# Experts' up product: 192 input rows taken as 128 rows and two 64-row halves instead of 96 and 96

**Profiler page.** How to read it: one execution, slowest core, us unless ns; L and a number is a source line. 1 busy time by engine, 2 the same in 40 slices (tenths; PEclk the granted TensorE clock), 3 DMA queues, 4 the chain that set the end, 5 groups by cost and what they waited for, 6 DMA issues and landing times. The chain is left out here.

```text
span 3512.1 us, 45024 instructions
## 1 busy us (share of the span) xinstructions
PE 2845.4 (81%) x12060; PEld 1612.5 (46%) x12061; DVE 2009.4 (57%) x3188; ACT 1398.5 (40%) x2445; POOL 1997.7 (57%) x1133
## 2 busy tenths in 40 slices
PE   4679999847877887787878787878766669999998
PEld 3557777611222221222212221222125669999998
DVE  2212332249789878888898888888847721111111
ACT  1212222235555555455545454455423323333332
POOL 5401111137788877887779777877857733333333
PEclk8869999958888888888888888888875589999999
DMA  4300000023213321223213221222213367776675
GB/s 118 94 14 14 13 13 13 10 78 111 94 49 102 102 92 62 98 90 102 84 66 102 93 99 48 98 95 81 76 50 109 103 159 162 162 162 163 163 164 117
DMA packets 182580, 318.20 MB, mean 91 GB/s; under 512 B 29828, under 2 KB 84765, under 8 KB 182278
## 3 DMA queue, kind: packets, MB, share of 16 engines
q1 hardware_dynamic: 153734, 285.28, 26.8%
q0 software_dynamic: 28800, 32.40, 5.0%
HBM read 245.60 MB, written 59.48 MB: 87 GB/s over the span
## 5 line engine op out<-in xcount | busy, mean ns | idle before, releaser
L778 POOL TENSOR_TENSOR arena<-arena 128x1024 f32<-128x1024 f32 x336 | 787.0, 2355 | 150.5 <-PE ps L1260 150.5
L1879 DVE TENSOR_TENSOR_SCAN ps<-ps,arena 128x1024 f32<-128x1024 f32 x288 | 658.5, 2286 | 222.7 <-ACT ps L1464 210.7
L1260 PE MATMUL ps<-arena,fold 128*32 128x512 f32 x1536 | 465.3, 693 | 343.6 <-DVE arena L1870 194.2
L1464 ACT ACTIVATE ps<-arena,nega 128x510 f32<-128x510 f32 x768 | 492.0, 673 | 24.6 <-DVE arena L1879 17.3
L708 POOL DMA_INDIRECT out_dram<-arena x136 | 212.0, 1559 | 466.2 <-DMA out_dram<-arena 233.0
L1205 PE MATMUL ps<-arena,wconv 128*96 128x512 f32 (+1 forms) x704 | 413.7, 706 | 2.1 <-DVE arena L1820 2.1
L959 PE MATMUL ps<-arena 96*128 96x128 f32 x3264 | 388.2, 276 | 0.0
L959 PEld LDWEIGHTS ps<-arena 96*128 96x128 f32 x3264 | 384.0, 193 | 0.0
L1260 PEld LDWEIGHTS ps<-arena,fold 128*32 128x32 f32 x1536 | 61.8, 115 | 676.2 <-issue 403.8
L1885 DVE TENSOR_TENSOR arena<-ps,arena 128x1024 f32<-128x1024 f32 x288 | 352.6, 1224 | 11.0
L1405 ACT ACTIVATE arena<-ps 128x768 f32<-128x768 f32 x136 | 110.2, 810 | 453.9 <-PE ps L959 453.9
(11 more groups left out here) (250 smaller groups left out, 4436.7 us busy)
## 6 DMA issues: line engine op xcount, KB each, us to landing
arena<-w_dram SPq DMA_DIRECT2D x136, 576.0 KB, 4.6
arena<-dt_scratch SPq DMA_DIRECT2D x192, 256.0 KB, 3.0
arena<-u_scratch SPq DMA_DIRECT2D x192, 256.0 KB, 3.5
arena<-bc_scratch SPq DMA_DIRECT2D x120, 256.0 KB, 3.7
arena<-slots_scratch SPq DMA_DIRECT2D x136, 97.0 KB, 3.3
dt_scratch<-arena SPq DMA_DIRECT2D x48, 256.0 KB, 3.6
u_scratch<-arena SPq DMA_DIRECT2D x48, 256.0 KB, 4.1
out_dram<-H SPq DMA_DIRECT2D x16, 384.0 KB, 2.6
```

The lines of the kernel that those rows point to most:

```text
L778: nc.gpsimd.tensor_tensor(hb[k % HRING], ub[q % 2], Bb[j][m].unsqueeze(1).broadcast_to([P, 2, BT]), ALU.mult)\
L1260: last = nc.tensor.matmul(ps[r:r + 32, 4, :], fold[:, :], hb[k % HRING][:, s, :], start=(m == 0), stop=(m == GROUPS - 1))
L1464: last = nc.scalar.activation(ps[:, b + s, :].rearrange("p (s t) -> p s t", s=SPB)[:, :, 1:SEQ], dtb[q % 2][:, s, :].rearrange("p (s t) -> ...
L1879: V.tensor_tensor_scan(out=buf if k in ON_POOL else da, data0=da, data1=buf, initial=0.0, op0=ALU.mult, op1=ALU.add).then_inc(scan.sem, 1)
```

**Starting point.**

| | before |
|---|---|
| median of three runs | 3512.76 us |
| profiled execution, its own time | 3513.94 us |
| span of the profile | 3512.1 us |
| TensorE matmul busy | 2845.4 us (81%) |
| up product (L959), matmul busy | 388.2 us, 3264 records |
| weight loads of the up product (L959), busy | 384.0 us |
| down product (L975), matmul busy | 287.5 us, 1632 records |
| GpSimd scatter-add (L708) | 136 issues, 212.0 us busy, 466.2 us idle before |
| DMA in the stretch 3200 to 3300 us | share 0.70, 164 GB/s |

**Computes.**

```python
x = _layernorm(hidden_states, ln_gamma, ln_beta)      # 192 features
tokens = x.reshape(-1, D)
logits = tokens @ router_w                            # 8 experts, the top 2 taken
...
h = jnp.einsum('td,edf->etf', tokens, w1)             # up: 192 -> 768
h = jax.nn.silu(h)
y = jnp.einsum('etf,efd->etd', h, w2)                 # down: 768 -> 192
out = jnp.einsum('te,etd->td', gates, y)
return residual + out.reshape(Bz, Sz, D)
```

**Change tried.** The 192 input rows are cut as 128 and 64. The 128-row part of each of the six output tiles is one matmul. Of the 64-row part, the weights of output tiles 0 to 2 lie in partitions 0 to 63 and those of tiles 3 to 5 in partitions 64 to 127, and the input's 64 rows lie in both halves: each slot row is loaded by two DMAs, features 0 to 191 and then features 128 to 191 once more with the gate and the token number behind them, so that the second transpose reads features 128 to 191 twice. The 576 KB of up weights of a block come in four DMAs where they came in one. The layer norm's scale and offset are loaded once more in the new layout by eight small DMAs. Beside what is shown, the buffers' sizes follow the layout and VectorE finds gate and token in columns 256 and 257.

```diff
-        w1b = [carve(KP, KT, FF) for _ in range(RING)]
+        w1b = [carve(P, FF + FF // 2) for _ in range(RING)]
...
-        xt = [carve(P, ROW) for _ in range(RING)]
-        xT = [carve(KP, KT, P) for _ in range(2)]
+        xt = [carve(P, ROW + LOW) for _ in range(RING)]
+        xT = [carve(P, 2, P) for _ in range(2)]
...
-        xt_loaded = [event(f"slot_rows{j}_loaded", 16) for j in range(RING)]
-        w1_loaded = [event(f"up_weights{j}_loaded", 16) for j in range(RING)]
+        xt_loaded = [event(f"slot_rows{j}_loaded", 2 * 16) for j in range(RING)]
+        w1_loaded = [event(f"up_weights{j}_loaded", 4 * 16) for j in range(RING)]
...
+            for v, c in ((mow2, 4), (mob2, 6)):
+                for dst, src in ((v[0:KP, 0:1], d["va_fm"][:, c:c + 1]),
+                                 (v[KP:P, 0:1], d["va_fm"][0:P - KP, c + 1:c + 2]),
+                                 (v[0:LOW, 1:2], d["va_fm"][P - KP:KP, c + 1:c + 2]),
+                                 (v[LOW:P, 1:2], d["va_fm"][P - KP:KP, c + 1:c + 2])):
+                    sp.dma_start(dst, src, allow_slow_non_contiguous=True).then_inc(s_we, 16)
...
-                    sp.dma_start(xt[j], slots[bass.ds(row, P), :]).then_inc(xt_loaded[j].sem, 16)
+                    sp.dma_start(xt[j][:, 0:D], slots[bass.ds(row, P), 0:D]).then_inc(xt_loaded[j].sem, 16)
+                    sp.dma_start(xt[j][:, D:], slots[bass.ds(row, P), P:]).then_inc(xt_loaded[j].sem, 16)
                     sp.wait_ge(e_up.sem, e_up.at(b - RING))
                     sp.sem_inc(s_alone, 1)
                     e = sp.value_load(expert_of[0:1, bass.ds(b, 1)], min_val=0, max_val=EXP - 1)
-                    sp.dma_start(w1b[j], d["w1"][:, bass.ds(e, 1), :, :].rearrange("p e k f -> p (e k) f"))\
-                        .then_inc(w1_loaded[j].sem, 16)
+                    w = lambda lo, hi, k, a, b: d["w1"][lo:hi, bass.ds(e, 1), k, a:b].rearrange("p e f -> p (e f)")
+                    for dst, src in ((w1b[j][0:KP, 0:FF], w(0, KP, 0, 0, FF)),
+                                     (w1b[j][KP:P, 0:FF], w(0, P - KP, 1, 0, FF)),
+                                     (w1b[j][0:LOW, FF:], w(P - KP, KP, 1, 0, FF // 2)),
+                                     (w1b[j][LOW:P, FF:], w(P - KP, KP, 1, FF // 2, FF))):
+                        sp.dma_start(dst, src).then_inc(w1_loaded[j].sem, 16)
...
-            for k in range(KT):
-                last = nc.tensor.transpose(ps[0:KP, 7, k * P:(k + 1) * P], xt[r][:, k * KP:(k + 1) * KP], ident[:, :])
+            for k in range(2):
+                last = nc.tensor.transpose(ps[:, 7, k * P:(k + 1) * P], xt[r][:, k * P:(k + 1) * P], ident[:, :])
...
-                for k in range(KT):
-                    w = w1b[r][:, k, f * P:(f + 1) * P]
-                    last = nc.tensor.matmul(ps[:, 2 * j + f // 3, (f % 3) * P:(f % 3 + 1) * P], w, xT[j][:, k, :],
-                                            start=(k == 0), stop=(k == KT - 1))
+                nc.tensor.matmul(ps[:, 2 * j + f // 3, (f % 3) * P:(f % 3 + 1) * P], w1b[r][:, f * P:(f + 1) * P],
+                                 xT[j][:, 0, :], start=(f % 3 == 0), stop=False, skip_group_check=True)
+            for f in range(FT // 2):
+                for n, rows in enumerate((slice(0, LOW), slice(LOW, P))):
+                    last = nc.tensor.matmul(ps[:, 2 * j + n, f * P:(f + 1) * P], w1b[r][rows, FF + f * P:FF + (f + 1) * P],
+                                            xT[j][rows, 1, :], start=False, stop=True, skip_group_check=True)
...
-            pe.wait_ge(s_we, 16)
+            pe.wait_ge(s_we, 16 * 9)
...
-                nc.scalar.activation(xT[j][:, k, :], ps[0:KP, 7, k * P:(k + 1) * P], ACT.Identity,
-                                     bias=mob[:, k:k + 1], scale=mow[:, k:k + 1]).then_inc(xT_kept.sem, 1)
+                nc.scalar.activation(xT[j][:, k, :], ps[:, 7, k * P:(k + 1) * P], ACT.Identity,
+                                     bias=mob2[:, k:k + 1], scale=mow2[:, k:k + 1]).then_inc(xT_kept.sem, 1)
```

More of the change, by code:

```diff
@@ L175, in build @@
         mow, mob = va[0:KP, 4:6], va[0:KP, 6:8]
+        mow2, mob2 = va[:, 24:26], va[:, 26:28]
         bfc, b0 = va[:, 8:14], va[:, 14:20]
@@ L1675, in _ @@
                     rows_act(act, NB - SENDS + j + 1, j + 1)
+            act.wait_ge(s_we, 16 * 9)
             act.wait_ge(s_tables, 1)
@@ L1917, in meta_dve @@
                 dve.wait_ge(added.sem, added.at(b - RING))
-            V.tensor_copy(gate_s[r], xt[r][:, D:D + 1]).then_inc(meta.sem, 1)
-            V.tensor_copy(tok_s[r], xt[r][:, D + 1:D + 2]).then_inc(meta.sem, 1)
+            V.tensor_copy(gate_s[r], xt[r][:, 2 * P:2 * P + 1]).then_inc(meta.sem, 1)
+            V.tensor_copy(tok_s[r], xt[r][:, 2 * P + 1:2 * P + 2]).then_inc(meta.sem, 1)
         def expert_dve(dve, b, q, r, first=False, last=False):
```

**Forecast.** The prediction took the chain of scatter-adds to bound the kernel, with SyncE near. 136 blocks x 0.09 us (4.94 for 4.85) made 12 us more, about 3524 us, with a range of 3475 to 3570 us.

**Outcome.** The kernel now needs 2.2% more time.

The kernel became slower: 3587.7 us median of six runs (3578.61 to 3608.66), against 3512.1 us for the kernel before run beside it (3508.5 to 3526.66). The ratio is 1.0215, with a 95% interval of 1.0183 to 1.0247. That is about 75 us more, outside the range predicted.

A forecast was written before the change was run, and what follows sets the result against it.

The forecast's parts named there:

- an added issue: On SyncE, each of four more DMA issues per block was put at 0.35 to 0.5 us.
- the chain of scatter-adds: Scatter-adds going one after the other, 4.89 us each, were to hide most of TensorE's gain: 4.95 to 5.0 us a block.
- likeliest direction: Whole kernel: slower by over 0.2%, chance 0.46, against 0.32 for faster and 0.22 for within 0.2%.
- SyncE's turn: SyncE's work for one block: 2.9 us before, 4.3 to 4.9 us with four more issues; called near.
- 0.1 us a landing: Scatter-adds: more and shorter packets beside them were estimated to lengthen each landing by 0.1 us; 0.4 us would cost 54 us.
- its sum: Expert stage: 136 blocks x 0.09 us (4.94 for 4.85) gives 12 us more, about 3524 us.
- the two 64-row halves run together: Up product on TensorE: if row halves run at the same time, 0.67 us go, leaving 4.18 us a block.

**Why the prediction was wrong.**

**The main cause of the loss is SyncE's issuing.** The change makes six DMAs per block out of two, all issued by SyncE, and its instruction stream then needs about 5.4 us a block (turns of 5.22 us, and of 5.94 us where its loop closes), more than the 4.85 us that TensorE used to take. TensorE waits for it: it is idle until a weight load lands, 12% of the stage. Cutting only the DMAs of the kernel before into six, with its matmuls untouched, gave 3600.7 us, a ratio of 1.0249, against 1.0215 for the change. Moving two of the changed kernel's six issues to ScalarE, with the same packets, gave 3477.0 us where the changed kernel took 3587.7 us; loading its weights with one DMA gave 3460.05 us.

**The steps that failed.** The prediction priced an added issue too low, took SyncE for near but not binding, and took the chain of scatter-adds for the limit. Its likeliest direction, slower, came true, but the path by which it expected that did not: the agreement in direction is luck.

**SyncE's turn: named as near, mis-sized, and left out of the sum.** The prediction put the old turn at 2.9 us and the new one, with four more issues, at 4.3 to 4.9 us. The old turn was right: at the start of the expert stage, where the trace shows no wait of SyncE, four turns of the kernel before take 2848.25 - 2836.59 = 11.66 us, 2.92 us each. Here is that stretch of its queue:

```profile
2836.59 0.36 SPq L671 DMA_DIRECT2D arena<-slots_scratch  x1
2837.88 0.35 SPq L675 DMA_DIRECT2D arena<-w_dram  x1
2839.38 0.35 SPq L671 DMA_DIRECT2D arena<-slots_scratch  x1
...
2848.25 0.35 SPq L671 DMA_DIRECT2D arena<-slots_scratch  x1
```

The term that failed is the price of an issue: (5.40 - 2.92) / 4 = 0.62 us on average, not 0.35 to 0.5. The 0.35 us that the prediction read from the trace is the DMA instruction alone; the instructions for the address, some 0.18 us, are not in it, and two of the four weight DMAs themselves take 0.49 to 0.50 us. At 0.62 us SyncE's turn, 5.40 us, passes TensorE's 4.85 us by 0.55 us, and 136 x 0.55 = 75 us is the loss. The four are not alike: with one weight DMA and two row loads a block, four turns at the start of the stage take 2838.29 - 2824.50 = 13.79 us, 3.45 us each, so the added row load cost 0.53 us and the three added weight DMAs (5.40 - 3.45) / 3 = 0.65 us each.

**The scatter-adds: wrong as a bound.** The prediction took the chain of scatter-adds, at 4.89 us a step, for a second limit, and added 0.1 us a landing for the shorter packets, a figure with nothing measured behind it. Even by its own terms the step would be 4.89 + 0.1 = 4.99 us and the loss 136 x 0.14 = 19 us; its sum took 4.94 us and so 12 us. The 4.89 us came from two steps; over 24 steps of the same chain, 3417.84 - 3301.06 = 116.78 us, a step is 4.87 us, which is TensorE's 4.85 us. With the weights in one DMA the same chain goes at 4.53 us a step, with landings of 3.6 us in the middle, and TensorE is busy for the whole of the 400 us from 3000 us. A chain that ended last names what ran late, not what was slow: my reading, which no run isolated, is that after a late start each step stays late by the same amount, at the pace of TensorE. Landings do differ between the kernels (medians): 3.7 us before, 4.2 us in the changed one, 4.1 us with only the DMAs cut, 3.6 us with one weight DMA, and 4.0 us where the halves went in turn. What sets them stays open, but the shorter packets of the weights were not enough for it: with the same packets and two issues moved to ScalarE, they were 3.7 us.

**TensorE: right in direction, half in size.** The prediction gave 0.67 us a block if the two 64-row halves run together, 4.18 us instead of 4.85. They do run together, but with one weight DMA, where TensorE is the limit, a block takes 4.53 us, 0.32 us less. The 64-row records take 0.87 us and not 0.67, the 128-row records 1.43 us instead of 1.34 (3204.39 - 3202.96 us), and the transposes, now 128 columns wide, 0.27 instead of 0.22 us. The single records of that block show where the time goes. Two 64-row records start 6 to 8 ns apart and pairs follow each other every 0.11 us, as fast as single full records, so the pairing itself gives all that was forecast. But from the last 128-row record to the first pair it is 0.20 us, from the first pair to the second 0.21 us, and from the last pair to the transposes 0.20 us, where 0.11 us parts two full records: each change between full rows and halves costs. With the halves one after the other instead of alternating the gain is gone: 3501.06 us, against 3460.05 us.

The Trainium skill, page "TensorE: Matmul & The Clock Gate", Part 3, says that a weight load overlaps matmuls in flight only when the row group differs, and that several row tiles run concurrently. The traces agree that two row halves run concurrently, and as to the order, with 0.87 us alternating and 1.20 us in turn. With the "only" they do not agree: in the kernel before, where no two records lie in different row halves, weight loads and matmuls were both busy for 100 of the 100 us from 3200 us.

**The two parts of the result.** From the first to the last start of the up product the stage took 657.3 us before. With the new matmuls, two row loads and one weight DMA it took 611.6 us, 45.7 us less; three weight DMAs more take it to 732.3 us, 120.7 us more. The two differences make the 75.0 us by the way they are taken, so their sum proves nothing; what bears them out is that the medians, at 3460.05 and 3587.7 us, lie apart by 127.7 us. The fourth of the added DMAs, the second row load, costs nothing while TensorE is the limit.

**What to carry to other kernels.**

Before a load is cut into pieces, work out how long one turn of the engine that issues it takes, by start-to-start times from a stretch where it waits for nobody, and compare it with the period of the stage; here an issue with a register in its address cost 0.62 us on average, and a turn of 2.92 us in a period of 4.85 us leaves room for three of them, 2.92 + 3 x 0.62 = 4.78 us by this sum, and not for four. One added issue in a period of 4.85 us, and two in one of 4.53 us, left TensorE full; three were not run. Lay weights out in DRAM as SBUF is to hold them, so that one DMA does: the same matmuls were then 1.4% faster than the kernel before instead of 2.15% slower. When a chain of steps ends last, ask whether it is slow or only late; a run at another pace tells.

**What the runs showed of the hardware.**

- Two 64-row matmuls in the two halves of the partitions, writing to two PSUM banks, overlap when they alternate: twelve records in 0.87 us, 1.54 times as fast as twelve of 96 rows in 1.34 us, at a granted clock of 1.00 (2.4 GHz). In turn they took 1.20 us. A pair starts within 6 to 8 ns, and the next pair 0.11 us later; the change from 128-row records to the first pair took 0.20 us.
- An issue costs the issuing engine time that does not follow its size: 0.53 us (3308.04 - 3307.51) for the weight DMA of 288 KB, and 0.52 and 0.69 us for two of 96 KB. On ScalarE two such issues a block found room beside its activations, with TensorE full. The Trainium skill, page "Trainium Kernel Development and Optimization", section "Key Constraints", says that issuing from several engines only saves the sequencer's issue time, since all run on the same 16 DMA engines. The runs agree, and here the issue time was more than the whole loss: 3477.0 us instead of 3587.7 us, and 3512.1 us before the change.
- Latency of the loads was not the matter: in the changed kernel a 96 KB weight load landed 2.9 us and the 288 KB one 3.0 us after its issue (medians), sooner than the 576 KB load before (4.6 us), with the DMA engines 63% busy.
